# Mixed output bias of an expert feed-forward layer: seeded into PSUM by ScalarE instead of added to the residual by GpSimd

## The edit

bo_mix is computed transposed (bo_mixT, two matmuls in place of one). ScalarE writes it into a tile's two PSUM banks, repeated for the 4 entries (seed_bo, at expert 1 of the tile before), and layer 3 accumulates onto it from its first matmul on. GpSimd has no work in the second phase. ScalarE does the first seed and the first cast of layer 3 ahead of the last relu of layer 2. After the last tile, copy, transposes, add and store go in halves, the second half's store from ScalarE's queue. The core of the diff:

```diff
@@ sync @@
             out_tiles(sp, tile)
-            store(NQ - 1, 1)
+
+            sp.wait_ge(s_out, NQ)
+            sp.dma_start(out[(NQ - 1) * Q:(NQ - 1) * Q + 2, :, :].rearrange("b n d -> n b d"),
+                         x1_in[1][:, 0:2, :]).then_inc(s_outst[1], 16)
+            sp.wait_ge(s_last, 16)
@@ gpsimd @@
-            def tile(d, par):
-
-                if at(d, 0):
-                    pool.wait_ge(s_bo, 1)
-                pool.wait_ge(s_x1in[par], half_count(d, par))
-                nc.gpsimd.tensor_tensor(x1_in[par][:], x1_in[par][:], bo_mix[:, None, :].to_broadcast([P, Q, D]),
-                                        ALU.add).then_inc(s_res, 1)
-
-            out_tiles(pool, tile)
@@ scalar @@
-            relu2(NU - 2, E - 2)
-            relu2(NU - 1, E - 1)
+
+            def seed_bo(par):
+
+                nc.scalar.activation(bank[:, 2 * par:2 * par + 2, :].rearrange("p k (q n) -> p k q n", n=N),
+                                     bo_mixT[:, :, None, :].to_broadcast([P, KC, Q, N]),
+                                     ACT.Copy).then_inc(s_boseed, 1)
+
+            def h2_hi(n, e):
+
+                act.wait_ge(s_zw, n + 1)
+                if some(n - 2):
+                    act.wait_ge(s_l3, n - 1)
+                nc.scalar.activation(h2h[:, e % 2, :], z2d[:, e % ZRING, :], ACT.Copy).then_inc(s_h2h, 1)
...
+            relu2(NU - 2, E - 2)
+            act.wait_ge(s_bo, 1)
+            act.wait_ge(s_z1, NU * KC)
+            seed_bo(0)
+            h2_hi(0, 0)
+            relu2(NU - 1, E - 1)
+
             def tile(d, par):
                 for e in range(E):
-                    act.wait_ge(s_zw, d * E + (e + 1))
-                    if some(d * E + (e - 2)):
-                        act.wait_ge(s_l3, d * E + (e - 1))
-                    nc.scalar.activation(h2h[:, e % 2, :], z2d[:, e % ZRING, :], ACT.Copy).then_inc(s_h2h, 1)
+                    if some(d - 1) or e > 0:
+                        h2_hi(d * E + e, e)
                     if e == 0 and some(d - 1):
                         copy_yT(d - 1, 1 - par)
+                    if e == 1 and some(d + 1, NQ):
+                        if some(d - 1):
+                            act.wait_ge(s_yT, d)
+                        else:
+                            act.wait_ge(s_z2, NU * KC)
+                        seed_bo(1 - par)
 
             out_tiles(act, tile)
-            copy_yT(NQ - 1, 1)
+
+            act.wait_ge(s_y, NQ - 1)
+            for c in range(KC):
+                act.wait_ge(s_l3, NU + c)
+                nc.scalar.activation(yT[:, c].rearrange("p q n -> p (q n)"), bank[:, 2 + c, :],
+                                     ACT.Copy).then_inc(s_yT, 1)
+            act.wait_ge(s_out, NQ + 1)
+            act.dma_start(out[(NQ - 1) * Q + 2:NQ * Q, :, :].rearrange("b n d -> n b d"),
+                          x1_in[1][:, 2:4, :]).then_inc(s_last, 16)
@@ vector @@
             def output(d, par):
 
                 dve.wait_ge(s_y, d + 1)
-                dve.wait_ge(s_res, d + 1)
+                dve.wait_ge(s_x1in[par], half_count(d, par))
...
             out_tiles(dve, tile)
-            output(NQ - 1, 1)
+
+            dve.wait_ge(s_x1in[1], half_count(NQ - 1, 1))
+            for half in range(2):
+                dve.wait_ge(s_y, NQ + half)
+                rows = x1_in[1][:, 2 * half:2 * half + 2, :].rearrange("p q d -> p (q d)")
+                nc.vector.tensor_tensor(rows, bank[:, 6 + half, :], rows, ALU.add).then_inc(s_out, 1)
@@ tensor @@
-                nc.tensor.matmul(bank[:, 6, 0:D], wT[:], bo_sb[:], start=True, stop=True).then_inc(s_bomix, 1)
+                for c in range(KC):
+                    ins = nc.tensor.matmul(bank[:, 6, c * N:(c + 1) * N], bo_sb[:, c * P:(c + 1) * P], wT[:],
+                                           start=True, stop=True)
+                ins.then_inc(s_bomix, 1)
...
                 pe.wait_ge(s_h2h, n + 1)
-                if e == 0 and some(d - 2):
-                    pe.wait_ge(s_yT, d - 1)
-                elif e == 0:
+                if e == 0:
+                    pe.wait_ge(s_boseed, d + 1)
+                if e == 0 and at(d, 0):
                     pe.wait_ge(s_wlo, NW + E)
-                    pe.wait_ge(s_z1, NU * KC)
-                    pe.wait_ge(s_z2, NU * KC)
                 for h in range(KC):
                     ins = layer(2, e, h, bank[:, 2 * par + h, :], h2h[:, e % 2], h2l[:, e % 2], s_h2l, n + 1,
-                                first=(e == 0), last=(e == E - 1))
-                ins.then_inc(s_l3, 1)
+                                seeded=True, last=(e == E - 1))
+                    if h == KC - 1 or (at(d, NQ - 1) and e == E - 1):
+                        ins.then_inc(s_l3, 1)
...
             out_tiles(pe, tile)
-            y_transposes(NQ - 1, 1)
+
+            pe.wait_ge(s_out, NQ - 2)
+            for c in range(KC):
+                pe.wait_ge(s_yT, NQ + c)
+                for q in range(Q):
+                    o = (q % 2) * D + c * P
+                    ins = nc.tensor.transpose(bank[:, 6 + q // 2, o:o + P], yT[:, c, q, :], ident[:])
+                    if c == KC - 1 and q % 2 == 1:
+                        ins.then_inc(s_y, 1)
```

More of the change, by code:

```diff
@@ L97, in adj_ffn_kernel @@
         wT = sb("wT", [E, N])
-        bo_mix = sb("bo_mix", [P, D])
+        bo_mixT = sb("bo_mixT", [P, KC, N])
         xh1 = sb("xh1", [P, HW], F32R)
@@ L214, in adj_ffn_kernel @@
         s_wT = sem("w_transposed")
-        s_bomix = sem("bo_mix_psum_ready")
+        s_bomix = sem("bo_mixT_psum_ready")
         s_bc = sem("w_broadcast_psum_ready")
         s_wb = [sem(f"w_broadcast_ready{i}") for i in range(2)]
-        s_bo = sem("bo_mix_ready")
+        s_bo = sem("bo_mixT_ready")
+        s_boseed = sem("bo_mixT_seeded")
         s_zd = [sem(f"z2_loaded{i}") for i in range(ZRING)]
@@ L227, in adj_ffn_kernel @@
         s_x1in = [sem(f"x1_loaded{i}") for i in range(2)]
-        s_res = sem("residual_ready")
         s_out = sem("out_ready")
         s_outst = [sem(f"out_stored{i}") for i in range(2)]
+        s_last = sem("last_half_stored")
         block = ctx.enter_context(nc.Block())
@@ L843, in softmax @@
                     dve.wait_ge(s_bomix, 1)
-                    nc.vector.tensor_copy(bo_mix[:], bank[:, 6, 0:D]).then_inc(s_bo, 1)
+                    nc.vector.tensor_copy(bo_mixT[:].rearrange("p c n -> p (c n)"),
+                                          bank[:, 6, 0:KC * N]).then_inc(s_bo, 1)
             slots(dve, slot)
@@ L937, in messages, with layer @@
                 ins.then_inc(s_msg, 1)
-            def layer(n, e, h, dst, hi, lo, lo_sem, lo_count, first=True, last=True):
+            def layer(n, e, h, dst, hi, lo, lo_sem, lo_count, seeded=False, last=True):
                 for c in range(KC):
                     rows = slice(c * R, (c + 1) * R)
-                    nc.tensor.matmul(dst, w_at(w_hi, n, e, c, h), hi[:, rows], start=(first and c == 0),
-                                     stop=False)
-                    nc.tensor.matmul(dst, w_at(w_lo, n, e, c, h), hi[:, rows], start=False, stop=False)
+                    nc.tensor.matmul(dst, w_at(w_hi, n, e, c, h), hi[:, rows], start=(not seeded and c == 0),
+                                     stop=False, skip_group_check=seeded)
+                    nc.tensor.matmul(dst, w_at(w_lo, n, e, c, h), hi[:, rows], start=False, stop=False,
+                                     skip_group_check=seeded)
                 if h == 0:
@@ L950, in layer @@
                     ins = nc.tensor.matmul(dst, w_at(w_hi, n, e, c, h), lo[:, rows], start=False,
-                                           stop=(last and c == KC - 1))
+                                           stop=(last and c == KC - 1), skip_group_check=seeded)
                 return ins
```

## The program it belongs to

```python
feat = jnp.mean(x, axis=0)
w = jax.nn.softmax(feat @ Wr + br, axis=-1)
h = relu(bn(einsum('bfd,edh->bfeh', x, W1) + b1))
h = relu(bn(einsum('bfeh,ehk->bfek', h, W2) + b2))
y = einsum('bfeh,ehd->bfed', h, Wo) + bo
return x + einsum('bfed,fe->bfd', y, w)      # x + FFN(layernorm(x))
```

## Baseline

| what | value |
|---|---|
| median of 3 runs | 2314.77 us (2311.73 to 2315.11) |
| the profiled execution, its span | 2311.3 us, 2309.5 us |
| TensorE matmul busy | 2269.9 us (98%) |
| TensorE weight load busy | 1853.4 us (80%) |
| VectorE busy | 1695.7 us (73%) |
| ScalarE busy | 1356.5 us (59%) |
| GpSimd busy | 221.5 us (10%) |
| VectorE, ScalarE in the last third | 9 and 3 to 5 tenths busy |
| mean granted TensorE clock | 0.993 |

### One profiled run, no edit

One profiled execution on the slowest core, in us unless ns is written; L12 is line 12 of the kernel. 1 busy time (PEld: TensorE's weight loads), 2 busy tenths in 40 slices (PEclk: granted clock), 3 DMA queues, 4 the chain that ended last, 5 costly groups with the idle time before them and its releaser, 6 DMA issues.

```text
span 2309.5 us, 33135 instructions
## 1 busy us (share of the span) xinstructions
PE 2269.9 (98%) x10204; PEld 1853.4 (80%) x10204; DVE 1695.7 (73%) x2890; ACT 1356.5 (59%) x1982; POOL 221.5 (10%) x300
## 2 busy tenths in 40 slices
PE   5999999999999999999999999999999999999998
PEld 4888888888888888888888888877877787887877
DVE  7766666666666666666666666549999999999997
ACT  4777667666677666766767667653433434343433
POOL 2100000000000000000000000001011111011111
PEclk7999999999999999999999999999999999999999
DMA  3323223322223222222323222346766676676765
GB/s 115 128 110 118 106 103 118 115 112 102 116 109 118 109 109 116 112 109 109 118 107 115 105 118 110 119 147 222 228 222 227 220 228 224 227 227 222 232 211 181
DMA packets 125344, 343.08 MB, mean 149 GB/s; under 512 B 11482, under 2 KB 51586, under 8 KB 125314
## 3 DMA queue, kind: packets, MB, share of 16 engines
q1 hardware_dynamic: 124018, 342.04, 41.8%
q10 hardware_dynamic: 1296, 0.66, 0.1%
HBM read 174.88 MB, written 167.77 MB: 148 GB/s over the span
## 4 chain that ended last, share of the span: by engine, by line
PE 88%; DVE 5%; issue 2%; ACT 1%; DMA 1%; DVEq 0%; ACTq 0%; SPq 0%
PE bank L950 29%; PE bank L943 27%; PE bank L945 27%; DVE h2l L863 4%; PE bank L935 2%; PE bank L917 1%; ACT h2h L639 1%; DMA z2d<-z_scratch 1%; DVE z2d L855 1%; PE bank L927 1%; DVE x_in L871 0%; DMA z_scratch<-z 0%; DVE h1l L773 0%; ACT z L500 0%; ACT x_buf L544 0%
## 5 line engine op out<-in xcount | busy, mean ns | idle before, releaser
L500 ACT ACTIVATE z<-bank,bn_shift,bn_scale 128x512 f32<-128x512 f32 x1024 | 785.7, 776 | 472.0 <-PE bank L950 467.7
L771 DVE CAST h1h<-z 128x1024 fp32r<-128x1024 f32 x256 | 177.5, 693 | 523.9 <-PE bank L950 522.2
L639 ACT ACTIVATE h2h<-z2d 128x1024 fp32r<-128x1024 f32 x256 | 271.1, 1060 | 392.7 <-PE bank L950 381.5
L943 PE MATMUL bank<-h1h,w_hi 128*128 128x512 f32 x1024 | 411.0, 401 | 0.0
L943 PE MATMUL bank<-h2h,w_hi 128*128 128x512 f32 x1024 | 402.0, 393 | 2.6 <-ACT h2h L639 2.6
L943 PE MATMUL bank<-xh,w_hi 128*128 128x512 f32 x1024 | 402.7, 393 | 0.7 <-ACT xh L524 0.7
L945 PE MATMUL bank<-xh,w_lo 128*128 128x512 f32 x1024 | 402.7, 393 | 0.0
L945 PE MATMUL bank<-h1h,w_lo 128*128 128x512 f32 x1024 | 400.4, 391 | 0.0
L945 PE MATMUL bank<-h2h,w_lo 128*128 128x512 f32 x1024 | 399.5, 390 | 0.0
L863 DVE TENSOR_TENSOR h2l<-z2d,h2h 128x1024 fp32r<-128x1024 f32 x256 | 350.4, 1369 | 53.0 <-ACT h2h L639 53.0
L855 DVE TENSOR_TENSOR z2d<-z2d,w_bcast 128x1024 f32<-128x1024 f32 x256 | 340.3, 1330 | 1.9 <-DMA z2d<-z_scratch 1.8
(11 more groups left out here) (92 smaller groups left out, 1870.2 us busy)
## 6 DMA issues: line engine op xcount, KB each, us to landing
z_scratch<-z SPq DMA_DIRECT2D x256, 512.0 KB, 2.6
z2d<-z_scratch SPq DMA_DIRECT2D x256, 512.0 KB, 4.0
x_ring<-in_x_dram SPq DMA_DIRECT2D x32, 512.0 KB, 4.2
x_scratch<-x_ring SPq DMA_DIRECT2D x32, 512.0 KB, 3.4
x_in<-x_scratch SPq DMA_DIRECT2D x32, 512.0 KB, 5.2
out_dram<-x_in SPq DMA_DIRECT2D x32, 512.0 KB, 4.8
w_raw<-in_L_ffn_W_dram SPq DMA_DIRECT2D x16, 256.0 KB, 2.9
w_raw<-in_L_ffn_Wo_dram SPq DMA_DIRECT2D x8, 256.0 KB, 3.3
```

Of the source, the lines that this page charges most:

```text
L500: return nc.scalar.activation(z, bank[:, b, :], ACT.Relu, bias=bn_shift[:, layer, i:i + 1], scale=bn_scale[:, layer, i:i + 1])
L639: nc.scalar.activation(h2h[:, e % 2, :], z2d[:, e % ZRING, :], ACT.Copy).then_inc(s_h2h, 1)
L771: nc.vector.tensor_copy(h1h[:, par], z1[:, par]).then_inc(s_h1h, 1)
L943: nc.tensor.matmul(dst, w_at(w_hi, n, e, c, h), hi[:, rows], start=(first and c == 0), stop=False)
```

## Timing with the edit

New time over old: 0.9889, so faster.

The changed kernel takes 2287.3 us (median of 5 runs, 2287.06 to 2290.58) against 2314.3 us before (5 runs, 2311.73 to 2315.11): a ratio of 0.9889, 95% interval 0.9875 to 0.9902. The profiled execution took 2288.01 us, its span is 2286.2 us; 23.3 us less than the span before.

A forecast was written before the change was run, and what follows sets the result against it. The prediction took TensorE to bound the kernel in layer 3, busy almost throughout. Its sum was 2314.8 - 26 - 2.3 - 1.5 = 2285 us, put at 2286 us as some waits may stay; range 2281 to 2297.

The forecast's parts named there:

- The mechanism: Layer 3: GpSimd's 2.41 us add stretches VectorE's split from 1.21 to 3.36 us; TensorE's loads wait twice per tile.
- The split behind the output add: Layer 3, VectorE: with the delay gone, this split should still come about 0.3 us early.
- The seed on ScalarE: Layer 3, once per tile: about 1.03 us in ScalarE's idle time, so nothing added on the path.
- The loop's term: Layer 3 tile loop: of 28.9 us in 62 load waits, about 26 us is lost time that removing GpSimd's add wins.
- The start's term: Start of layer 3: the first cast ahead of the last relu takes most of a 3.0 us wait, 2.3 us.
- The tail's term: After the last tile: copy, transposes and add overlap in halves, with a smaller last store, 1.5 us.

## Review

### Why the prediction was nearly right, and where its terms were not

**The main cause.** Of the 27 us (2314.3 to 2287.3 us), about 21 came from one thing: GpSimd no longer runs an add of 128 x 1024 once per tile, while VectorE works. The kernel before with this add alone left out took 2290.5 us, against 2312.1 us with it on the same chip; the changed kernel with an add of the same size on a scratch tile, which nothing reads, took 2310.1 us. Between the same two points of the tile loop, 717.6 us passed before and 696.8 us after.

**The mechanism held.** The prediction said that VectorE's split (the instruction that makes h2l, the low part, which TensorE loads as weights) takes 3.36 us in place of about 1.2 where it meets the add, and that TensorE's loads wait for it twice in each tile, the second time because VectorE has no room to catch up. In the kernel before, 18 of the 32 adds met a split and 14 the weighing ahead of it, with the same effect. In the changed kernel the 62 waits for h2l have become 2, none in the loop, and VectorE's splits and weighings there all take 1.21 to 1.23 us. With an add that nothing reads, both waits of a tile are back, and VectorE makes no pause between them. The instruction that met an add ended 1.07 to 1.10 us behind it in all 64 adds of the two traces that have them: it did not run slower, it stood still. The Trainium skill, "SBUF — State Buffer", section "SBUF: two separate sides", says that VectorE and GpSimd take turns on a shared pair of ports as an exclusive lock for a whole instruction, where VectorE has two SBUF inputs and GpSimd reads SBUF too. By these ends, 1.07 to 1.10 us behind the add, the trace agrees. Only a third of what VectorE lost reached TensorE: 65.7 us of VectorE time were saved, 20.8 us of the loop. The split behind the output add, forecast to come about 0.3 us early without the delay, ends 0.14 us before its load (1593.10 against 1593.24): half the room forecast, but no wait.

**The seed on ScalarE was rightly put at nothing.** It took 1.02 us per tile, next to the 1.03 us read for it from a copy of the same size, in time that ScalarE had idle; the loop lasts 696.77 us with it and 696.76 us without it.

**The loop's term was too large: 26 us forecast, 21.7 us measured.** The failing step is the conversion of the loads' waits into lost time: 28.9 us of waits less 0.04 us each. A wait costs TensorE less than it lasts. In the trace of the kernel before, each expert has two groups of h2l matmuls, and their loads follow one another 1.36 us apart, except around a wait:

```profile
1803.25 0.41 PEld L950 LDWEIGHTS bank<-h2l,w_hi 128*128 128x128 f32 x2
...
1804.92 0.30 PEld L950 LDWEIGHTS bank<-h2l,w_hi 128*128 128x128 f32 x2 [0.34 <-DVE h2l L863]
...
1806.18 0.42 PEld L950 LDWEIGHTS bank<-h2l,w_hi 128*128 128x128 f32 x2
```

Over the two steps 2.93 us passed in place of 2.72, so 0.21 us were lost by a wait of 0.34 us; around a wait of 0.51 us (1820.71 to 1823.81) it was 3.10 - 2.72 = 0.38 us. So 0.13 us of each of these two was free. The first matmul of a group starts 0.23 us after its load otherwise (1803.48 after 1803.25), but together with the load behind the wait (both 1804.92): a part of the load's lead takes up the delay. From the first h2l load of expert 2 (1562.36 before, 1562.46 after) to the last one (2301.69 and 2280.05) the traces differ by 21.7 us. One of the 62 waits, of 0.5 us, lies ahead of that stretch and is there in both kernels; the other 61 waits, of 28.4 us, cost 21.7 us, so on average 0.11 us of each was free, not 0.04.

**The start's term did not come: 2.3 us forecast, nothing measured.** That the cast stood behind the last relu of layer 2 was right, and the wait for it shrank from 3.0 to 0.5 us. The prediction stopped there and did not ask what TensorE would meet next. It met a wait of 3.0 us for h2l some 8 us on, behind a z2 block (an input of layer 3) whose load is issued after the last spill. The first load for h2l began 2.84 us earlier than before (1554.13 against 1556.97), and two experts later the lead was gone (1562.46 against 1562.36). With the cast put back behind the relu, the second wait is gone and the first is back (2.2 us), and the time (2288.7 us) can't be told from the changed kernel's.

The load itself also took longer with the early cast: from its issue to the weighing 4.9 to 5.5 us in the three traces with it, 4.25 to 4.4 us in the three without. With it the next two loads, of residual rows and of a z2 block, were issued 1.3 and 1.8 us behind this one, without it 2.2 and 4.1 us, and in the changed kernel the DMA engines were busy at 0.95 to 1.03 from 1555 to 1561 us. That these loads hold each other up is likely from that; no run shows it alone.

**The tail's term held: 1.5 us forecast, 1.66 us in the traces** (6.93 to 5.27 us from the last copy's start to the end). With copy, transposes, add and store of the last tile in one piece again it is 6.88 us.

**The sum.** The terms of the traces, 21.7 us of the loop, 1.66 us of the tail and 0.1 us lost at the start, give the spans' 23.3 us. The medians differ by 27.0 us, as the profiled execution before (2311.3 us) was below all its timed ones and that after (2288.01 us) a little above its median; in 13 further executions the kernel before had a median of 2312.1 us. So the forecast of 29.8 us of gains, 2286 us with a little held back, came within 1.3 us of the measured 2287.3 us partly by luck: the scatter of the executions made up for terms that were too large.

### What to carry to other kernels

That nobody waits for an elementwise instruction on GpSimd does not make it free. Before GpSimd's idle share is read as room, look at what VectorE does meanwhile, and for VectorE instructions that take about three times their usual time (here 3.36 in place of 1.21 us). Read lost TensorE time from the distance of successive matmuls or loads, not from the sum of the loads' waits. And when a wait is taken away at a change of stage, follow the next blocks to the load that feeds them; the stall may only move.

### What was not expected of the hardware

After a stall of TensorE at the start of layer 3 the granted clock fell to half (2.4 to 1.2 GHz) in some executions and not in others. In the changed kernel with the whole tail it read 0.50 between 1564 and 1566 us, after TensorE had stood from about 1560.5 to 1562.7, and came back to 1.00 by 1567, at a price of 1.7 us; in the profiled execution of the changed kernel, after a stall at the same place that was not shorter (1559.9 to 1562.5), it stayed at 1.00, as it did in that of the kernel before, which stood for 2.6 us. In the other three experiments it fell too, after 1.8 to 2.6 us without matmuls, and the lost shares add up to 1.7 us in each. This is one source of scatter, of the size of the start's and tail's terms; how many of the executions without a trace had it stays open.
